# A second tile per group made by the matrix engine instead of gathered, in seven of the groups of a graph layer

**Trace summary.** How to read it: one execution, slowest core, us unless ns; L and a number is a source line. 1 busy time by engine, 2 the same in 40 slices (tenths; PEclk the granted TensorE clock), 3 DMA queues, 4 the chain that set the end, 5 groups by cost and what they waited for, 6 DMA issues and landing times.

```text
span 527.0 us, 9969 instructions
## 1 busy us (share of the span) xinstructions
PE 427.0 (81%) x3216; PEld 321.7 (61%) x3216; DVE 367.6 (70%) x989; ACT 172.2 (33%) x402; POOL 376.9 (72%) x388
## 2 busy tenths in 40 slices
PE   0319986999999997987887887887887888788797
PEld 0218873677777774764664665665665666577476
DVE  6986646788788887666767766757666757767642
ACT  1852234352432342232412414214214223331400
POOL 8347776677777777777777777777777777777730
PEclk9999999799999999899999999999999999999999
DMA  6192224422222222222222222222222222222210
GB/s 176 36 231 59 52 58 117 98 65 63 63 58 62 63 60 63 57 57 61 63 57 60 63 60 59 60 57 60 63 57 63 62 59 59 66 55 56 58 37 10
DMA packets 30209, 35.31 MB, mean 67 GB/s; under 512 B 7104, under 2 KB 23708, under 8 KB 30111
## 3 DMA queue, kind: packets, MB, share of 16 engines
q0 software_dynamic: 11776, 24.14, 17.7%
q1 hardware_dynamic: 17082, 9.78, 7.3%
q10 hardware_dynamic: 1296, 0.71, 0.5%
HBM read 30.44 MB, written 4.16 MB: 66 GB/s over the span
## 4 chain that ended last, share of the span: by engine, by line
PE 71%; issue 12%; DVE 7%; DMA 5%; POOL 3%; ACT 1%; DVEq 0%; SPq 0%; POOLq 0%
PE acc L817 21%; PE out_ps L385 15%; PE misc L299 10%; PE out_ps L367 8%; PE acc L436 5%; POOL G L503 3%; PE node_ps L355 3%; PE node_ps L800 3%; PE misc L800 2%; PE out_ps L369 2%; ACT union_a L666 1%; DMA cnt_table<-union_a 1%; DMA G<-h_table,src_t 1%; PE out_ps L800 1%; DVE vv L937 1%
## 5 line engine op out<-in xcount | busy, mean ns | idle before, releaser
L503 POOL DMA_INDIRECT G<-h_table,src_t x368 | 360.3, 979 | 126.4 <-issue 103.9
L817 PE MATMUL acc<-oh,G 128*128 128x224 f16 (+1 forms) x782 | 139.4, 303 | 59.7 <-issue 53.9
L1106 DVE TENSOR_TENSOR S<-S,acc 128x384 f32 x196 | 107.5, 548 | 79.4 <-PE acc L817 78.5
L817 PEld LDWEIGHTS acc<-oh,G 128*128 128x128 f16 x782 | 68.1, 100 | 124.2 <-issue 89.5
L1095 DVE TENSOR_SCALAR oh<-iota,seg 128x384 f16<-128x384 f16 (+1 forms) x395 | 104.2, 322 | 10.5 <-issue 10.5
L385 PE MATMUL out_ps<-w_all,union_a 128*128 128x128 f32 (+1 forms) x768 | 94.0, 276 | 0.0
L462 DVE TENSOR_TENSOR union_a<-S,acc 128x512 f32<-128x512 f32 (+1 forms) x100 | 67.0, 675 | 33.1 <-PE acc L436 20.2
L385 PEld LDWEIGHTS out_ps<-w_all,union_a 128*128 128x128 f32 (+1 forms) x768 | 89.3, 189 | 0.1
L299 PE MATMUL misc<-hh,union_c 128*128 128x256 f16 x575 | 76.4, 278 | 0.0
L334 ACT ACTIVATE hN<-node_ps 128x1024 f32<-128x1024 f32 x25 | 25.6, 1023 | 152.4 <-PE node_ps L355 144.9
L327 ACT ACTIVATE dg<-id,wmask 128x128 f16<-128x128 f16 x200 | 60.8, 389 | 0.0
(11 more groups left out here) (112 smaller groups left out, 225.9 us busy)
## 6 DMA issues: line engine op xcount, KB each, us to landing
G<-h_table,src_t POOLq DMA_INDIRECT x368, 2.6
h_table<-hh SPq DMA_DIRECT2D x5, 320.0 KB, 3.4
out_dram<-os SPq DMA_DIRECT2D x24, 64.0 KB
src_row<-in_src_dram SPq DMA_DIRECT2D x23, 64.0 KB, 3.1
xs<-in_x_dram SPq DMA_DIRECT2D x4, 320.0 KB, 5.2
w_all<-in_L_gnn_W_node_dram SPq DMA_DIRECT2D x1, 512.0 KB
union_a<-cnt_table SPq DMA_DIRECT2D x2, 200.0 KB, 2.5
piece_table<-rc_p SPq DMA_DIRECT2D x1, 300.0 KB, 3.0
```

Of the source, the lines that this page charges most:

```text
L503: nc.gpsimd.indirect_dma_start(out=G[:, slot, :], out_offset=None, in_=h_table[:, :], in_offset=bass.IndirectOffsetOnAxis(ap=index, axis=0 ...
L817: last = nc.tensor.matmul(window[:, :, 0:w], G[:, 2 * g_slot + a, part * D:(part + 1) * D], oh[:, o, a, 0:R * w].rearrange("p (t n) -> p t ...
L1106: nc.vector.tensor_tensor(span, span, window[:, :, 0:w], ALU.add).then_inc(s_add, 1)
```

**Timings so far.**

- median of 3 runs: 529.89 us (528.47 to 530.26)
- the profiled execution: 528.76 us, of which its span from first to last instruction 527.0 us
- busy share of the span: PE 81%, POOL 72%, DVE 70%, ACT 33%
- mean granted TensorE clock: 0.99
- gathers: 368
- tiles made by PE: 23

**Reference program.**

```python
h = jnp.maximum(_layernorm(x, axis=-1), 0.0)
hW = jnp.einsum('nd,tdf->tnf', h, W_edge) + b_edge[:, None, :]
msg = hW[etypes, src]
seg = dst * T + etypes
counts = jax.ops.segment_sum(jnp.ones(msg.shape[0]), seg, num_segments=N * T)
agg = jax.ops.segment_sum(msg / counts[seg][:, None], dst, num_segments=N)
hN = jnp.einsum('nd,tdf->tnf', h, W_node) + b_node[:, None, :]
out = x + jax.nn.relu(hN[ntypes, jnp.arange(N)] + agg)
```

**Modification.** A list of **jobs** replaces the count of one made tile per group. Groups 1 to 23 keep their job, and groups 9, 11, 13, 15, 17, 19 and 21 have a second one, four steps later: 30 made tiles instead of 23, 361 gathers instead of 368. A second job's compares stand at v 2, 3 and 4 and its matmuls at v 4, 5 and 6 of the odd group; the tile is the second one of the pair at v 3 of the next group. PE counts up `fetch_mm` after each of the three parts, no more after the last alone, and each compare waits for the job before it to have used that part of the buffer. SP loads the rows for all jobs of a group, each after the cast of the job two before it. ACT copies a second job's tile after it has zeroed the sums. PE's wait for the copy is moved behind the spread matmul, into the step of whichever pair has a made tile.

```diff
-        def fetch_pair(f):
-            return LATE + PPB * (f + 1) + PPB - 1
+        def fetch_jobs():
+            steps = []
+            for g in range(1, NB - 1):
+                steps.append(PPB * g)
+                if g % 2 == 1 and 9 <= g <= NB - 4:
+                    steps.append(PPB * g + PPB // 2)
+            return steps
+        jobs = fetch_jobs()
+        PARTS3 = len(FETCH_PARTS)
+        def fetch_pair(k):
+            return LATE + jobs[k] + PPB - 1
+        def group_of(k):
+            return jobs[k] // PPB
+        fetched_pairs = {fetch_pair(k): k for k in range(len(jobs))}
+        def compare_at(step):
+            for k, first in enumerate(jobs):
+                ahead = 3 if first % PPB == 0 else 2
+                if first - ahead <= step < first - ahead + PARTS3:
+                    return k, step - first + ahead
+            return None
+        def made_at(step):
+            for k, first in enumerate(jobs):
+                if first <= step < first + PARTS3:
+                    return k, step - first
+            return None
...
-        def sp_load_row(sp, f, p):
-            sp.wait_ge(row_used, f + 1)
+        def sp_load_row(sp, k):
+            sp.wait_ge(row_used, k + 1)
...
-        def dve_fetch(dve, b, p, use, part):
+        def dve_fetch(dve, k, part):
+            p = k % 2
             if part == 0:
-                dve.wait_ge(row_in[p], (use + 1) * 16)
+                dve.wait_ge(row_in[p], (k // 2 + 1) * 16)
...
-                dve.wait_ge(fetch_mm, b + 1)
-                dve.wait_ge(row_used, b + 3)
+                dve.wait_ge(row_used, k + 3)
+
+            dve.wait_ge(fetch_mm, PARTS3 * k + part + 1)
...
-        def pe_fetch(pe, b, part):
-            pe.wait_ge(fetch_oh, 3 * b + part + 1)
+        def pe_fetch(pe, k, part):
+            pe.wait_ge(fetch_oh, PARTS3 * k + part + 1)
             if part == 0:
-                pe.wait_ge(fetched, b + 1)
...
-            if part == 2:
-                last.then_inc(fetch_mm, 1)
+                pe.wait_ge(fetched, k + 1)
...
+            last.then_inc(fetch_mm, 1)
-        def act_fetch(act, b):
-            act.wait_ge(fetch_mm, b + 2)
+        def act_fetch(act, k):
+            act.wait_ge(fetch_mm, PARTS3 * (k + 2))
...
-            return a == 1 and pair != PAIRS - 1 and pair >= LATE + PPB and (pair - LATE) % PPB == PPB - 1
+            return a == 1 and pair in fetched_pairs
...
-                    if 2 <= b + 1 < NB - 2:
-                        sp_load_row(sp, b + 1, (b + 1) % 2)
+                    for k in range(2, len(jobs)):
+                        if group_of(k) == b + 2:
+                            sp_load_row(sp, k)
...
-                            act_fetch(act, b - 1)
+                            made = [k for k in range(len(jobs)) if group_of(k) == b]
+                            act_fetch(act, made[0])
                             act_zero_quarters(act, b - 1, (g - 1) % 4)
+                            if len(made) == 2:
+                                act_fetch(act, made[1])
...
-                        if v == PPB - 1 and before:
-                            pe.wait_ge(fetched, 4 * i + g + 1)
...
+                        if is_fetched(pair, 1):
+                            pe.wait_ge(fetched, fetched_pairs[pair] + 2)
                         sums(pair, u % 4)
-                        if before and v in (0, 1, 2):
-                            pe_fetch(pe, b, v)
+                        made = made_at(pair - LATE)
+                        if made is not None:
+                            pe_fetch(pe, made[0], made[1])
...
-                        if v in (5, 6, 7) and b < NB - 2:
-                            if v == 5 and b == 0:
+                        compare = compare_at(pair - LATE)
+                        if compare is not None:
+                            if compare == (0, 0):
                                 dve.wait_ge(count_set, 2)
-                            dve_fetch(dve, b, b % 2, b // 2, v - 5)
+                            dve_fetch(dve, compare[0], compare[1])
```

More of the change, by code:

```diff
@@ L269, in sp_load_rc @@
                          ).then_inc(rc_in[p], 16)
-        def fetch_pair(f):
-            return LATE + PPB * (f + 1) + PPB - 1
-        def sp_load_row(sp, f, p):
-            sp.wait_ge(row_used, f + 1)
-            tile = 2 * fetch_pair(f) + 1
-            sp.dma_start(src_row[:, p, :],
+        def fetch_jobs():
[25 more added lines that the diff above has]
+            sp.wait_ge(row_used, k + 1)
+            tile = 2 * fetch_pair(k) + 1
+            sp.dma_start(src_row[:, k % 2, :],
                          src[bass.ds(tile * P, P)].rearrange("(o e) -> o e", o=1).to_broadcast([P, P])
-                         ).then_inc(row_in[p], 16)
-        def dve_fetch(dve, b, p, use, part):
+                         ).then_inc(row_in[k % 2], 16)
+        def dve_fetch(dve, k, part):
+            p = k % 2
             if part == 0:
-                dve.wait_ge(row_in[p], (use + 1) * 16)
+                dve.wait_ge(row_in[p], (k // 2 + 1) * 16)
                 nc.vector.tensor_scalar(src_r16[:, p, :], src_row[:, p, :], float(-MID), None,
                                         ALU.add).then_inc(row_used, 1)
-                dve.wait_ge(fetch_mm, b + 1)
-                dve.wait_ge(row_used, b + 3)
+                dve.wait_ge(row_used, k + 3)
+            dve.wait_ge(fetch_mm, PARTS3 * k + part + 1)
             first, end = FETCH_PARTS[part]
@@ L292, in dve_fetch @@
                                     node_of[:, first:end, :], ALU.is_equal).then_inc(fetch_oh, 1)
-        def pe_fetch(pe, b, part):
-            pe.wait_ge(fetch_oh, 3 * b + part + 1)
+        def pe_fetch(pe, k, part):
+            pe.wait_ge(fetch_oh, PARTS3 * k + part + 1)
             if part == 0:
-                pe.wait_ge(fetched, b + 1)
-            for k in range(*FETCH_PARTS[part]):
-                last = nc.tensor.matmul(misc[:, 0:2 * D], fetch[:, k, :], hh[:, k, :],
-                                        start=(k == 0), stop=(k == NB - 1))
-            if part == 2:
-                last.then_inc(fetch_mm, 1)
-        def act_fetch(act, b):
-            act.wait_ge(fetch_mm, b + 2)
-            nc.scalar.activation(G[:, 2 * slot_of(fetch_pair(b)) + 1, :], misc[:, 0:2 * D],
+                pe.wait_ge(fetched, k + 1)
+            for c in range(*FETCH_PARTS[part]):
+                last = nc.tensor.matmul(misc[:, 0:2 * D], fetch[:, c, :], hh[:, c, :],
+                                        start=(c == 0), stop=(c == NB - 1))
+            last.then_inc(fetch_mm, 1)
+        def act_fetch(act, k):
+            act.wait_ge(fetch_mm, PARTS3 * (k + 2))
+            nc.scalar.activation(G[:, 2 * slot_of(fetch_pair(k)) + 1, :], misc[:, 0:2 * D],
                                  ACT.Copy).then_inc(fetched, 1)
@@ L530, in _ @@
             with sp.If(bad < 1):
-                sp_load_row(sp, 0, 0)
-                sp_load_row(sp, 1, 1)
+                sp_load_row(sp, 0)
+                sp_load_row(sp, 1)
                 sp.wait_ge(c_out, 2 * CITERS + 1)
@@ L766, in _ @@
                 pe.sem_inc(s, 2)
-            pe.sem_inc(fetch_mm, 1)
+            pe.sem_inc(fetch_mm, PARTS3)
             pe.sem_inc(pair_mm, BODY)
@@ L856, in body @@
                         if last_group and v == 5:
-                            pe.wait_ge(fetched, NB - 1)
+                            pe.wait_ge(fetched, len(jobs) + 1)
                             pe_out_node(pe, NB - 2, 1, misc)
```

**Forecast.** POOL's back-to-back gathers were taken as the bound: seven fewer save 8.7 us, 21 added compares cost 2.8, other engines nothing, so 5.9 us off and a median of 524.0 us; range 520.3 to 527.5 us.

**Outcome.** Change in run time: -1.2%.

The changed kernel takes 523.87 us (median of 8 runs, 522.09 to 526.92) where the kernel before takes 530.02 us (8 runs beside them, 528.47 to 531.22). The ratio is 0.988, with a 95% interval of 0.9857 to 0.9903: 6.15 us by the medians, and 5.1 to 7.6 us by the interval. The forecast was 524.0 us. The executions of the changed kernel spread over 5 us, so that an agreement to 0.1 us is luck.

What follows compares the result with a forecast made beforehand.

Steps and rivals of the forecast that it cites:

- POOL is what takes 19.3 us: Groups from about 203 us on: POOL's back-to-back gathers set the time, 1.25 us each; seven fewer save 8.7 us.
- The price of a compare: On POOL: gathers that start while a DVE compare runs get longer, 0.13 us per compare, 2.8 us for 21.
- PE at nothing: On PE: 25 more matmuls per tile fit its idle time, 18.4 us in an odd group under POOL's 19.3; cost nothing.
- the tile's 3.0 us: On PE: the time of one made tile's 25 matmuls, about 3.0 us.
- may also move to better or worse phases: Regular compares, 14 groups of them, may shift against the gathers' starts; taken as inside the range.
- the mean of 45 compares: Between 217 and 490 us: 6.0 us of longer gathers over 45 compares, 0.13 us each, taken for the 21 added.
- the third rival: POOL, v 2 to 4 of odd groups: compares hold it more than gathers save, from 0.42 us each; 532.3 us; chance 0.04.
- SP, ACT and the waits at nothing: Seven row loads of 3.1 us, a copy of 0.384 us per tile and the changed waits cost nothing.
- Free compares: On POOL: second jobs' compares fall between gathers' starts and cost nothing; 8.7 us saved, 521.2 us; chance 0.12.
- PE and DVE as the bound: Odd groups: made part and compares end to end take 20.7 us; at worst nothing gained, 529.9 us; chance 0.05.

Runs made afterwards that it cites:

- the gathers alone: Kernel before with the seven gathers left out and nothing in their place, so seven tiles hold wrong edges: 521.16 us against 529.84.
- the runs with pieces: Compares cut into instructions of three blocks; in the kernel before, with nothing else changed: 524.87 us against 530.42.
- one long compare: Kernel before with the three compares of a tile joined into one of 25 blocks at v 5: 542.34 us against 530.21.
- in pieces the matmuls: Kernel before with compares cut into three-block instructions and the 175 second-job matmuls added, all 368 gathers kept: 523.79 us against 530.42.
- the matmuls alone: Kernel before with the 175 second-job matmuls added on one-hots already there, no compare added, all 368 gathers kept: 532.09 us against 529.84.
- the parts alone: Kernel before with one part each: seven gathers left out, 521.16 us; row loads, casts and 21 compares added, 534.32; 175 matmuls added, 532.09; before 529.84.
- In pieces: Changed kernel with every compare cut into three-block instructions: 516.57 us, ratio 0.9746 to the kernel before; with only second-job loads, casts and compares added to before: 0.9928.
- the release in parts: Tested by the changed kernel with a job's first compare waiting for all of the job before it: 524.57 us, ratio 0.9879 to the kernel before.
- thirteen: Changed kernel with compares cut into three-block instructions and a second tile in each of groups 9 to 21, 355 gathers: 511.66 us against 530.42.

**Why the prediction was right.**

*What bounds.* "POOL is what takes 19.3 us" holds: the gathers alone give back their 8.7 us in full, and in every run the last gather's start is the sum of POOL's own gathers and gaps.

*The price of a compare.* Forecast 0.13 us each, 2.8 us for 21. By the same reading the changed kernel shows 10.3 us on 66 compares, 0.16 each, in its profiled execution, which is one of the longer ones; from the medians the price of all that was added is 8.7 - 6.15 = 2.5 us. One trace can't tell which of the two is the typical one. The mechanism stands: the runs with pieces and with one long compare move the time by 5.5 and 12.1 us, and the excess of the gathers by 4.3 and 13.1 us. The rows also say why 0.13 is a fair mean. A held gather loses what is left of the compare at its start, less 0.945 - 0.82 = 0.125 us. For a compare of 0.70 us and starts spread evenly over POOL's 1.25 us that gives 0.575 x 0.575 / 2 / 1.25 = 0.13 us, an estimate. The Trainium skill, SBUF — State Buffer, "Who interferes with whom", infers that descriptor generation is left alone by a tensor_tensor; the gather of 1.52 us above says otherwise. The Trainium skill, in the same section, calls the port pair that DVE and GpSimd share an exclusive lock, so that whichever comes second is blocked. The holds shown above agree with it, in this one direction only: of the changed kernel's 87 compares since 103 us 53 began inside a gather, and they took 0.68 to 0.71 and 0.76 us where the others took 0.67 to 0.73 and 0.76 to 0.79.

*PE at nothing.* Right in what it claimed: 18.21 us of work fit in a group of 19.20, with 1 us to spare, and in pieces the matmuls cost nothing; the tile's 3.0 us were 2.7. Incomplete in the sum: with whole compares the matmuls alone cost 2.3 us, by moving the regular compares to where a gather that they hold loses more. The prediction named this movement ("may also move to better or worse phases") and left it at zero in the mean. Added up, the parts alone (-8.7 + 4.5 + 2.3) would give 1.9 us saved, while the change saves 6.15: a price made by phase is not a sum of parts. In pieces, where a hold is short, they do add up: -8.7 + 1.7 - 1.1 makes 8.1 us saved, and the change is worth 0.9896 - 0.9746 of 530 us there, 8.0 us. That the total met the forecast to 0.1 us rests on the mean of 45 compares being a fair one for 66, and on luck with the phases: the same reading of the profiled execution gives 4.3 us for the added compares instead of 2.8. (8.7 / 21 in the third rival is 0.41, not 0.42; nothing hangs on it.)

*SP, ACT and the waits at nothing.* Right as a whole; the release in parts was worth nothing that can be measured.

*The rivals.* Free compares (521.2 us) did not come, though the pieces show what that would be worth and more. PE and DVE as the bound did not come with seven second tiles; PE came with thirteen. Compares that cost more than the gathers did not come in the change; with one long compare per tile the price went up by 12.1 us.

**What to carry to other kernels.**

Find the engine whose instructions stand back to back in the stage in question, not the one with the highest share: here PE at 81% had time to give, and POOL at 72% had none. When POOL issues gathers without a pause, look at which DVE instruction runs at the moment that a gather starts (here the compares of two SBUF operands held it, the adds with one operand in PSUM did not), and cut the long ones short; the extra DVE time was free here, and the cut alone was worth about as much as the whole change (0.9896 and 0.9880). Check first that the sum of gathers and gaps gives the start of the last one: then nothing else can be on that path. Test the parts of a change singly, but don't add their prices when each of them moves the phase of the others.

**What the runs showed of the hardware that was not expected.**

A gather that was held ended about 0.82 us after the DVE instruction that held it, with compares of 0.67, 0.76 and 1.82 us alike, and with one-hots of 384 columns. One-hots of 224 columns and adds with an operand in PSUM held none.

In the counting stage the granted clock differed between executions, with little effect on the work done. Two rows of the changed kernel's windows, then the same ones of before:

```profile
50.00:60.00 10.00, 10.00 (x107) 8.32 (x106) 6.83 (x22) 2.34 (x20) 7.87 (x8) 0.50 0.21 55
60.00:70.00 10.00, 10.00 (x111) 8.68 (x109) 5.94 (x18) 2.29 (x20) 7.56 (x9) 0.50 0.21 55
```

```profile
50.00:60.00 10.00, 10.00 (x107) 8.32 (x105) 6.02 (x18) 2.35 (x20) 7.56 (x9) 1.00 0.20 50
60.00:70.00 10.00, 10.00 (x117) 9.11 (x116) 6.08 (x21) 1.77 (x15) 7.78 (x8) 1.00 0.21 54
```

At 0.50 (1.2 GHz) PE issued 107 and 111 matmuls in 10 us, at 1.00 (2.4 GHz) 107 and 117, more than nine in ten of them with 44 columns: this stage loses little, where 16 matmuls of 128 float32 columns went from 1.96 to 3.59 us (the run with gathers left out, above). The change has no part in this stage, and PE was busy throughout in both; why the clock stood lower there in some executions was not tried.
